# The low part of the fourth hidden chunk moved from POOL to DVE in a routed FFN

## What was changed

DVE now makes the low part of all four chunks in the loop, and one semaphore counts them. POOL no longer has this operation; its residual waits for the fourth low part of the tile instead. For the three early tiles DVE already made it, in the same place.

```diff
@@ -257,7 +257,7 @@
         s_zth, s_ztl = sem("zn_transposed_high"), sem("zn_transposed_low")
         s_h = sem("hidden_chunks")
         s_hr, s_hh, s_hh_act = sem("relu_chunks"), sem("hidden_high"), sem("hidden_high_by_scalar")
-        s_hl, s_hl3 = sem("hidden_low"), sem("hidden_low_of_the_last_chunk")
+        s_hl = sem("hidden_low")
         s_free = sem("ring_tiles_read")
         s_tok = sem("tokens_copied")
         s_yp = sem("output_products")
@@ -597,10 +597,7 @@
             def second_layer(g, i, chunks=range(KH)):
                 pe.wait_ge(s_y, TH * (g + 1))
                 for c in chunks:
-                    if c < KH - 1:
-                        pe.wait_ge(s_hl, (KH - 1) * g + c + 1)
-                    else:
-                        pe.wait_ge(s_hl3, g + 1)
+                    pe.wait_ge(s_hl, KH * g + c + 1)
                     for t in range(TH):
                         for hid, ws in ((hh, (w2_h[i], w2_l[i])), (hl_, (w2_h[i],))):
                             for k, w in enumerate(ws):
@@ -965,16 +962,9 @@
                         dve.wait_ge(s_hh_act, HALF_H * g + c + 1)
                     else:
                         dve.tensor_copy(hh[:, c, :], hr[:, c, :]).then_inc(s_hh, 1)
-                    if c < KH - 1:
-                        if c >= HALF_H:
-                            dve.wait_ge(s_hh, (KH - HALF_H) * g + c - HALF_H + 1)
-                        dve.tensor_tensor(hl_[:, c, :], hr[:, c, :], hh[:, c, :].bitcast(F32),
-                                          ALU.subtract).then_inc(s_hl, 1)
-
-            def last_hidden_low(g):
-                dve.wait_ge(s_hh, (KH - HALF_H) * (g + 1))
-                dve.tensor_tensor(hl_[:, KH - 1, :], hr[:, KH - 1, :], hh[:, KH - 1, :].bitcast(F32),
-                                  ALU.subtract).then_inc(s_hl3, 1)
+                        dve.wait_ge(s_hh, (KH - HALF_H) * g + c - HALF_H + 1)
+                    dve.tensor_tensor(hl_[:, c, :], hr[:, c, :], hh[:, c, :].bitcast(F32),
+                                      ALU.subtract).then_inc(s_hl, 1)
 
             def residual(g):
                 dve.wait_ge(s_rt, 16 * (g + 2))
@@ -1094,7 +1084,6 @@
             hidden_parts(0, range(1, HALF_H))
             find_slots(B - 1)
             hidden_parts(0, range(HALF_H, KH))
-            last_hidden_low(0)
             region_ends()
             low_transposed(1)
             dve.wait_ge(s_b2, 32)
@@ -1102,14 +1091,12 @@
             finish_tile(0)
             make_table()
             hidden_parts(1, range(KH))
-            last_hidden_low(1)
             low_transposed(2)
             residual(1)
             dve.wait_ge(s_pi, NT * B)
             split_quarter(1, 1, 0)
             finish_tile(1)
             hidden_parts(2, range(KH))
-            last_hidden_low(2)
             residual(2)
             split_quarter(1, 1, 1)
             finish_tile(2)
@@ -1261,9 +1248,7 @@
                     tiles, base = counts[i]
                     with pool.Fori(0, tiles) as n:
                         g = EARLY + base + n
-                        pool.wait_ge(s_hh, (KH - HALF_H) * (g + 1))
-                        pool.tensor_tensor(hl_[:, KH - 1, :], hr[:, KH - 1, :], hh[:, KH - 1, :].bitcast(F32),
-                                           ALU.subtract).then_inc(s_hl3, 1)
+                        pool.wait_ge(s_hl, KH * (g + 1))
                         pool.wait_ge(s_rt, 16 * (g + 2))
                         pool.wait_ge(s_y, TH * (g + 1))
                         hold(pool)
```

## What the kernel has to compute

```python
x = x + gnn(layernorm(x), adj, W, b)          # 16 x 512 tokens of 256
xf = layernorm(x).reshape(-1, 256)
idx = argmax(xf @ Wg + bg)                    # one of 8 experts per token
for e in range(8):
    h = relu(xf @ W1[e] + b1[e])              # 512 hidden
    y = h @ W2[e] + b2[e]
    out = where(idx == e, y, out)
x = x + out
```

## Where the time went without the edit

| what | us |
|---|---|
| time, median of three (lowest, highest) | 443.64 (443.09, 443.69) |
| the profiled execution, and its span | 442.65, 440.8 |
| busy: PE, DVE, ACT, POOL | 415.8, 321.4, 250.9, 312.5 |
| chain that ended last, whole span: PE, POOL | 37%, 26% |
| of that chain: POOL `res`, POOL `hl_` | 9%, 4% |
| POOL `res`, mean of one | 1.293 |

### Profiler output for the unedited kernel

One profiled execution on the slowest core, in us unless ns is written; L12 is line 12 of the kernel. 1 busy time (PEld: TensorE's weight loads), 2 busy tenths in 40 slices (PEclk: granted clock), 3 DMA queues, 4 the chain that ended last, 5 costly groups with the idle time before them and its releaser, 6 DMA issues.

```text
span 440.8 us, 12121 instructions
## 1 busy us (share of the span) xinstructions
PE 415.8 (94%) x3386; PEld 401.4 (91%) x3387; DVE 321.4 (73%) x839; ACT 250.9 (57%) x607; POOL 312.5 (71%) x351
## 2 busy tenths in 40 slices
PE   9899999999999999969899899999899998999990
PEld 6699999999999999959799899999899998999990
DVE  5759888888888888887766677667567686576550
ACT  5854444444455554444667567666666755765670
POOL 6265888888888888766367667677677767667762
PEclk9999999999999999998999999999999999999997
DMA  7972444444444441244435364252252522221110
GB/s 251 347 252 98 145 145 144 145 145 146 145 145 146 145 143 51 95 151 169 144 118 187 103 217 129 80 168 96 87 172 91 177 66 102 73 79 49 46 48 4
DMA packets 40479, 57.78 MB, mean 131 GB/s; under 512 B 4734, under 2 KB 29182, under 8 KB 40448
## 3 DMA queue, kind: packets, MB, share of 16 engines
q1 hardware_dynamic: 29536, 35.22, 25.3%
q0 software_dynamic: 6624, 16.92, 10.1%
q10 hardware_dynamic: 4288, 5.25, 3.6%
HBM read 38.07 MB, written 20.62 MB: 133 GB/s over the span
## 4 chain that ended last, share of the span: by engine, by line
PE 37%; POOL 26%; issue 15%; DMA 7%; DVE 6%; POOLq 5%; SPq 1%; ACT 0%; DVEq 0%; ACTq 0%
PE ao_ps L519 12%; PE pi_ps L498 10%; PE pj_ps L498 10%; POOL res L1270 9%; POOL out L1176 7%; DMA rt<-expert_rows 5%; POOL hl_ L1265 4%; POOL tok_early L1275 3%; DVE y L993 2%; PE ao_ps L515 2%; POOL expert_rows L1219 2%; POOLq L1262 1%; DMA out<-y,tok 1%; POOLq L1270 1%; PE zt_ps L426 1%
## 5 line engine op out<-in xcount | busy, mean ns | idle before, releaser
L1176 POOL DMA_INDIRECT out<-y,tok x72 | 75.3, 1046 | 65.0 <-DVE y L993 52.8
L1219 POOL DMA_INDIRECT expert_rows<-x,slot_i x64 | 68.8, 1074 | 21.0 <-issue 16.4
L761 ACT ACTIVATE hr<-pj_ps,b_t 128x256 f32<-128x256 f32 x72 | 34.2, 475 | 74.1 <-PE pj_ps L593 72.4
L675 ACT ACTIVATE mj_h<-pj_ps,rs 128x264 fp32r<-128x264 f32 x64 | 30.7, 481 | 65.6 <-PE pj_ps L498 64.0
L971 DVE TENSOR_TENSOR hl_<-hr,hh 128x256 fp32r<-128x256 f32 x108 | 46.0, 427 | 28.2 <-ACT hh L764 25.4
L519 PE MATMUL ao_ps<-mj_h,adj_h 128*128 128x264 f32 x256 | 64.8, 284 | 0.0
L519 PE MATMUL ao_ps<-mj_l,adj_h 128*128 128x264 f32 x256 | 64.8, 284 | 0.0
L1211 POOL TENSOR_TENSOR x<-xin,mi 128x528 f32<-128x528 f32 x32 | 44.7, 1397 | 12.0 <-ACT xin L686 11.9
L519 PEld LDWEIGHTS ao_ps<-mj_l,adj_h 128*128 128x128 f32 x256 | 48.2, 188 | 0.0
L519 PEld LDWEIGHTS ao_ps<-mj_h,adj_h 128*128 128x128 f32 x256 | 48.2, 188 | 0.0
L607 PE MATMUL ao_ps<-ew_h,hh 128*128 128x256 f32 x152 | 45.5, 299 | 1.9 <-POOL hl_ L1265 1.1
(11 more groups left out here) (194 smaller groups left out, 1383.9 us busy)
## 6 DMA issues: line engine op xcount, KB each, us to landing
rt<-expert_rows SPq DMA_DIRECT2D x38, 260.0 KB
xt<-x_t SPq DMA_DIRECT2D x16, 512.0 KB, 4.7
xin<-x SPq DMA_DIRECT2D x16, 512.0 KB, 3.7
stage<-L_ffn_W ACTq DMA_DIRECT2D x10, 512.0 KB
stage<-L_ffn_W SPq DMA_DIRECT2D x6, 512.0 KB
expert_rows<-filling SPq DMA_DIRECT2D x9, 260.0 KB, 2.9
out<-y,tok POOLq DMA_INDIRECT x72
stage<-adj_t SPq DMA_DIRECT2D x2, 512.0 KB, 7.6
```

What stands on the lines that cost most here:

```text
L675: act.activation(mj_h[b % 2][:, t, :], pj_ps[t % 2][:, 0:GX], ACT.Identity, scale=rs1[b % 2][:, t:t + 1]).then_inc(s_mjh, 1)
L761: act.activation(hr[:, c, :], h_ps[c], ACT.Relu, bias=b1_t[:, bass.ds(e * KH + c, 1)]).then_inc(s_hr, 1)
L1176: pool.indirect_dma_start(out=out_rows, out_offset=bass.IndirectOffsetOnAxis(ap=tokens.bitcast(U32), axis=0), in_=values, in_offset=None, ...
L1219: pool.indirect_dma_start(out=rows, out_offset=bass.IndirectOffsetOnAxis(ap=slot_i[b % 2][:, t:t + 1].bitcast(U32), axis=0), in_=x1[b % X1 ...
```

## On the chip

Faster: a run takes 2.5% less time than it did.

| | before | after |
|---|---|---|
| time, median of four (lowest to highest), us | 443.37 (442.5 to 443.69) | 432.44 (432.25 to 432.65) |
| profiled execution, and its span, us | 442.65, 440.8 | 432.32, 430.6 |
| busy PE, DVE, POOL, us | 415.8, 321.4, 312.5 | 410.3, 327.8, 287.8 |

The ratio is 0.9747, interval 0.9727 to 0.9767: 10.9 us faster, about twice the forecast. DVE gained 6.4 us of work and POOL lost 24.7 us, but neither figure is the gain; that is read from who waits for whom.

The account below looks back on a forecast made before the run. In split tiles POOL's 6.45 us round was taken as the bound, then TensorE's 6.12: 0.33 us in some 20 tiles, at most 6.6 us; with listed waits of 5.3 us, forecast gain 5.6 us, to 438.0 us, range 435.8 to 441.0.

Parts of the forecast that it names:

- POOL's round would fall below TensorE's: Expert loop, tiles that split weights: POOL's round falls from 6.45 to about 5.7 us, below TensorE's 6.12 us.
- DVE had room for the operation: Split tiles: DVE idles 1.01 us before its weight split, so the new operation of about 0.43 us fits ahead of it.
- the gain is 0.33 us in each of some 20 split tiles, at most 6.6 us: Expert loop: POOL's round of 6.45 us less TensorE's 6.12 us, saved in each tile that splits weights.
- the starts of pairs would give part of the gain back: Around starts of expert pairs, POOL's loop-register time brings part of the wait back through residual and y; no size given.
- the sum: Expert loop: 0.33 us for each of some 20 split tiles, so a gain of at most 6.6 us.
- the waits listed for the low part, 5.3 us: Weight loads waiting for POOL's low part, 5.3 us in 16 places, taken as the most direct reading of what falls away.
- DVE beside POOL's earlier residual was the way to a slower kernel: Split tiles: stretched DVE operations delay split and y, about 0.1 us over the present round, ending at 445.6 us; slower 0.04.

## Afterwards

### Why the forecast had the right direction and half the size

**The main cause of the measured gain.** In the kernel before, tiles that split weights ran in a ring of 6.45 us through POOL and DVE: POOL's low part 0.70 us from start to start, 1.93 from the residual's start to DVE's token copy, 0.08 to y, 1.30 to the first store, 1.29 to the second, 1.15 back to the next low part:

```profile
306.10 1.30 POOL L1270 TENSOR_TENSOR res<-rt,b_sb 128x512 f32 x1
307.33 0.67 POOL L1275 COPY tok_early<-rt 128x2 int32 x1
308.03 0.17 DVE L990 COPY tok<-tok_early 128x2 int32<-128x2 int32 x1
308.11 0.75 DVE L993 TENSOR_TENSOR y<-ao_ps,res 128x256 f32<-128x256 f32 x2
309.41 0.99 POOL L1176 DMA_INDIRECT out<-y,tok  x1 [1.41 <-DVE y L993]
310.70 1.13 POOL L1176 DMA_INDIRECT out<-y,tok  x1 [0.30 <-issue]
```

TensorE needs 6.00 to 6.17 us for its round. The change cuts the 0.70 us out, POOL is left with up to 0.40 us of idle time per tile, and TensorE sets the pace: 31 rounds of the loop, each from TensorE's transposes for one tile to those for the next, fell from 200.6 to 190.4 us, 10.2 of the 10.9 us. Two runs show it. With DVE still making the low part, but an extra operation whose result nobody reads, 0.75 us in most tiles, put on POOL ahead of the residual, the kernel took 444.39 us, as slow as before. With the low part left on POOL, but the weight split moved behind y so that the ring lost 0.48 us elsewhere, it took 437.22 us. So the length of the ring cost the time, by making the low part late, and not that the low part came from a slower engine.

**That POOL's round would fall below TensorE's, and that DVE had room for the operation: right.** POOL's ring came to 5.7 us (6.11 less 0.40 of idling, and 5.70 measured where it did not idle), as forecast, and the fourth low part ended 0.58 us before POOL began its residual, in a tile where TensorE's second layer never stopped.

**That the gain is 0.33 us in each of some 20 split tiles, at most 6.6 us: about right in size for the ordinary rounds, and no limit for the whole.** The ordinary rounds, 25 of the 31, gave 4.8 us. There are 24 split tiles, not 20, but only some 15 rounds gained, because behind the start of a pair POOL, which had waited there, had no backlog; and TensorE's own round is 6.00 us for every other expert, not 6.12 as read from the last expert alone, so some gained 0.43 us.

**That the starts of pairs would give part of the gain back, through the residual and y, because POOL spends time on loop registers there: this step failed.** Nothing came back. Five rounds at changes of expert and one with a pause of POOL were 6.82 to 7.66 us long and fell to 6.13 to 6.77, 5.4 us together, more than all ordinary rounds; the sum had put them at a small loss, from no row. Nor is it POOL that pays at the starts of pairs: in the kernel before it waited there 0.87, 1.26 and 1.22 us for DVE's high part. TensorE was late. Its first weight load for the new pair comes 2.12 to 2.15 us after the last low part of the old one, before as after, and as the low part now comes 0.6 to 0.8 us earlier for TensorE, the idle time of its matmuls there fell from 1.10 to 1.12 us to 0.25 to 0.52. That the 2.1 us is TensorE's own loop code, held up behind its wait for the low part, fits this and is not shown. The pause of 1.25 us between two stores is POOL's own: before, TensorE then waited 0.98 us for the low part, after, not at all. An extra operation of 0.48 us on POOL took the slack away again and cost about 2.9 us (435.34 us), with ordinary rounds of up to 6.71 us where POOL had fallen behind.

**That the waits listed for the low part, 5.3 us, are the most direct reading of what falls away: wrong as a measure.** The list names only stalls at the second layer (5.6 us from 225 us on). TensorE's listed waits for its own issue at the starts of experts fell too, from 4.3 to 1.7 us at the weight loads from 225 us on. The distance from tile to tile, 200.6 us for 31 rounds against 190.4, is the measure that leaves nothing out.

**That DVE beside POOL's earlier residual was the way to a slower kernel: the right danger, kept off by the other half of the change.** The residual waits for the fourth low part, so it falls on the weight split, which has time. Let go after the first low part, it ran beside DVE's third: that operation went from 0.43 to 2.19 us and the kernel took 464.46 us. The move pays only together with the wait.

### What to carry to other kernels

Follow the bound as a ring from one tile's operation to the same one of the next tile, over engines, and sum its links: an operation that ends together with another link (here POOL's token copy, 0.04 us after DVE's split) can be removed without gain, and 0.7 us on a link is worth its length only until the next engine binds. When a change takes an engine off the bound, count the changes of the loop and the pauses as well as the ordinary rounds: here six such rounds gave 5.4 of 10.2 us, since a pause of POOL had been paid by TensorE and each new pair began a fixed 2.1 us after the last low part. Where two engines hold each other up, a wait that costs nothing can choose which operation is held up; move work and wait together.

### What the hardware showed beyond that

DVE operations with both inputs in SBUF got on hardly at all while POOL's residual ran: the weight split took 0.68 us by itself, 1.47 us where it overlapped the residual for 0.91 us, and 2.02 to 2.54 us in eleven tiles in which it met an extra POOL operation and then the residual; the low part went from 0.43 to 2.19 us. In three tiles with the extra operation it was the other way: the split took 0.72 to 0.74 us and the residual 1.73 to 1.75 in place of 1.29. In turn POOL's token copy took 0.18 us alone and 0.66 us behind the split. A DVE subtraction of the same width with one input in PSUM took 0.69 us both with POOL's low part running beside it over its whole length and without. The Trainium skill, "SBUF — State Buffer", section "Who interferes with whom", says that a DVE instruction with two SBUF inputs contends with a GpSimd instruction that reads SBUF, and one with at most one SBUF input, outside the two-port modes, does not; these durations agree. The same page of the Trainium skill says, in section "SBUF: two separate sides", that whichever starts first gets the shared ports for its whole instruction. The records do not show that order in the case of 2.19 us: the DVE operation is recorded 0.58 us ahead of the residual and yet ends 0.30 us after it, and which of the two was really first stays open, as spans on POOL are rough.

TensorE's round was 6.00 us for experts whose weights lie in one pair of buffers and 6.13 to 6.17 us for those in the other, with first-layer matmuls of 276 and 282 ns (medians). What makes the difference was not looked for.
